# Gated delta attention: the decay matrix built on ScalarE from gate sums that a DMA spreads to all partitions, in place of products on TensorE

## The chip, the cores and the metric

The kernel runs on 8 cores of one Trainium2 chip, the same program on each. The metric is the device time of the slowest core, in microseconds (us). Inside a core, TensorE (PE), VectorE (DVE), ScalarE (ACT) and GpSimd (POOL) each work through their own list of instructions in order, SyncE (SP) issues the DMAs in order, and semaphores tie the lists together.

## The reference, cut to what matters

The kernel computes six layers, each added to `x` and normalised. The change touches the fourth alone, a gated delta rule with 16 heads over 4 sequences of 512 tokens:

```python
def step(S, inp):
    q_t, k_t, v_t, g_t, b_t = inp
    S = S * jnp.exp(g_t)[..., None, None]
    kv_mem = jnp.einsum('bhk,bhkv->bhv', k_t, S)
    delta = (v_t - kv_mem) * b_t[..., None]
    S = S + jnp.einsum('bhk,bhv->bhkv', k_t, delta)
    o_t = jnp.einsum('bhk,bhkv->bhv', q_t, S)
    return (S, o_t)
...
g = -jnp.exp(A_log) * jax.nn.softplus(hidden_states @ W_a + dt_bias)
o = _gated_delta_rule(q, k, v, g, beta)
```

Cut into chunks of 128 tokens, the rule needs in each chunk the matrix D[j, i] = exp(g_{j+1} + ... + g_i) for token j at or before token i: what is left at i of something written at j. With c the running sum of g, that is exp(c_i - c_j).

## The kernel before, in words

`delta_attention` works on pairs: a pair `i` is one head and two of the four sequences, `s` = 0 and 1, each with 4 chunks of 128 tokens; there are 32 pairs. The main loop has 36 iterations and holds three pairs at a time: in iteration `it` pair `a = it` is projected (`project`), convolved and turned (`turn_k`, `gram`, `turn_v`), pair `n = it - 3` has its triangular inverses completed (`off_left`, `off_both`, `double5`, `decayed_left`, `double6`), and pair `r = it - 4` goes through the scan over its chunks (`weigh`, `grow`, `recall`) and its outputs. What stands in each engine's list is written out by hand; there is no scheduler.

The order of the steps on PE in one iteration, as far as it matters here: `project` for the keys of s = 1, `weigh` of chunk 1, `turn_v(a - 1, 1)`, **`decays(n, 0)`**, `grow` of chunk 1, `turn_k(a, 0)` and so on to `turn_k(a, 1)`, `recall` of chunk 3, **`decays(n, 1)`**, `project` for the values of s = 1, `weigh` of chunk 3, `gram(a, 1)`, `off_left` of level 6, in an even iteration `own_queries` and in an odd one `own_gates`, `off_both` of level 6, the outputs.

D is made so: POOL multiplies a triangle of ones by the gates (`gm`, L1839), PE multiplies another triangle by that (L1460, 128x512) and adds -30000 over the masked part of the last 64 columns with a small bfloat16 product (L1462), both in `side_bank`, and ACT takes the exponential (`expo`, L1711) into `d_t`. DVE multiplies the inverse (L1991, L1997, L1999) and the scores (L2009, `p_t`) by it. Two of POOL's `gm` stand inside `solve`, the elimination on 32x32 blocks, after its column 20; the others behind it.

On ACT the two calls of `expo` stand among these steps of one iteration: `off_left` 5 (L1717, `y`), **`expo(n, 0)`**, tap of the values (L1668), `turned_k(a, 1)` (L1680), `key_sums` (L1688), **`expo(n, 1)`**, `delta` of the scan (L1727), `tanh`, `roots` (L1696, with a table load), `off_left` 6 (L1717), then in an even iteration `tap_q` (L1732) and in an odd one `tanh_z` (L1749, with a table load). Further on come `turned_v` (L1704), `rest` of chunk 0 (L1724), the taps of the keys (L1668), `rest` of chunk 1, and `turned_v` for s = 1. One bank, `turn_bank`, takes all the turned keys and values, so `turn_k(a, 0)` waits until ACT has read `turned_v(a - 1, 1)` out of it.

## Time and profile before

| | us |
|---|---|
| median of 3 runs | 2233.33 |
| lowest and highest of them | 2228.08, 2410.09 |
| the profiled execution | 2238.58 |
| its span, slowest core (core 0) | 2237.0 |
| spans of the 8 cores | 2216.8 to 2237.0 |
| PE, DVE, ACT, POOL busy in the span | 1884.8, 1376.1, 1072.0, 718.7 |

The span runs from the first to the last instruction of a core; 1.58 us of the profiled execution lie outside it. The delta stage takes the part from about 910 to 2063 us of core 0's span. "Busy" counts the time in which an engine executes, and an engine may be busy for most of a stretch and still wait for another at the point that sets the pace.

### The profile page before, as it was taken

Reading aid. Unit: us, or ns where it says so; the run is one execution under the profiler, and the core shown is the slowest. Engines: PE = TensorE matmul, PEld = TensorE weight load, DVE = VectorE, ACT = ScalarE, POOL = GpSimd, SP = SyncE. Lnnn points to the kernel's source line nnn. Section 1 sums busy time; section 2 is a strip of 40 time slices with the busy share of each in tenths; the row PEclk is TensorE's granted clock in tenths of the full one; section 3 lists DMA queues with packets and bytes.
Section 4 is the critical chain, followed back from the end, with each engine's and each line's share of the span. In section 5 each row is a group of like instructions: output and inputs, shape, how many; then the busy total and the mean of one; then the engine's idle time right before and its main releaser. Section 6 shows DMA issues by size and latency. Waiting matters only on the chain. (4 is left out here: it accounts for less than half of the span.)

```text
span 2237.0 us, 41593 instructions; the slowest of 8 cores (2216.8 to 2237.0 us)
## 1 busy us (share of the span) xinstructions
PE 1884.8 (84%) x11742; PEld 1127.7 (50%) x11750; DVE 1376.1 (62%) x2878; ACT 1072.0 (48%) x2612; POOL 718.7 (32%) x1256
## 2 busy tenths in 40 slices
PE   6999969988656665687999999999999999977874
PEld 2444424443223332344666666666666666655552
DVE  0544365677557676465777777777777777744235
ACT  1111125655656665464665666666666566533111
POOL 1101101111045655023444544345553344550000
PEclk9999978898868787898999999999999999977887
DMA  7000024100000000111101111111111110112900
GB/s 214 19 19 1 0 71 137 38 29 30 23 1 1 1 1 1 51 36 41 44 12 43 42 40 41 44 23 32 44 37 42 44 44 14 23 23 87 259 1 10
DMA packets 140877, 92.89 MB, mean 42 GB/s; under 512 B 110192, under 2 KB 119536, under 8 KB 137328
## 3 DMA queue, kind: packets, MB, share of 16 engines
q1 hardware_dynamic: 138928, 80.52, 13.6%
q10 hardware_dynamic: 1728, 9.71, 1.5%
q8 instruction: 104, 1.70, 0.3%
q14 instruction: 117, 0.96, 0.1%
HBM read 80.75 MB, written 8.91 MB: 40 GB/s over the span
## 5 line engine op out<-in xcount | busy, mean ns | idle before, releaser
L1413 PE MATMUL bank<-da_x_t,da_weights 128*128 128x512 f32 x1024 | 488.1, 601 | 2.0 <-ACT da_decay_end L1659 1.4
L1860 POOL TENSOR_TENSOR da_outer_product<-da_blocks_inv,da_blocks_in 128x126 f32<-128x126 f32 (+22 forms) x496 | 191.7, 386 | 295.2 <-DMA da_blocks_in<-da_grams 228.4
L1413 PEld LDWEIGHTS bank<-da_x_t,da_weights 128*128 128x128 f32 x1024 | 175.9, 191 | 143.2 <-issue 140.8
L1864 POOL TENSOR_TENSOR da_blocks_inv<-da_blocks_inv,da_outer_product 128x126 f32<-128x126 f32 (+22 forms) x496 | 196.2, 396 | 71.4 <-POOL da_outer_product L1860 0.8
L1928 DVE SCALAR_TENSOR_TENSOR da_k_feat<-bank,da_taps,da_k_feat 128x511 f32<-128x511 f32 (+2 forms) x192 | 143.5, 747 | 30.3 <-ACT da_k_feat L1668 16.6
L1928 DVE SCALAR_TENSOR_TENSOR da_v_feat<-bank,da_taps,da_v_feat 128x511 f32<-128x511 f32 (+2 forms) x192 | 142.9, 744 | 16.8 <-ACT da_v_feat L1668 2.5
L1839 POOL TENSOR_TENSOR da_gm<-squares,da_g_log 128x512 f32<-128x512 f32 x64 | 67.6, 1066 | 245.3 <-PE bank L1462 245.3
L852 PE MATMUL bank<-w_tern,tf_xq_t 128*128 128x352 bf16 x512 | 106.3, 369 | 37.8 <-DVE tf_h L1038 37.8
L529 ACT ACTIVATE xa_probs<-bank,xa_neg_max 128x512 f32<-128x512 f32 x128 | 87.0, 684 | 88.1 <-DVE xa_neg_max L613 85.2
L613 DVE TENSOR_REDUCE xa_neg_max<-bank 128x1 f32<-128x512 f32 x128 | 82.3, 685 | 74.4 <-PE bank L450 74.3
L460 PEld LDWEIGHTS bank<-squares,xa_probs 128*128 128x128 f32 x512 | 61.3, 152 | 92.7 <-issue 92.7
L1724 ACT ACTIVATE da_rest<-bank,da_scales 128x128 f32<-128x128 f32 x192 | 61.3, 370 | 97.0 <-PE bank L1512 96.3
L460 PE MATMUL bank<-squares,xa_probs 128*128 128x128 f32 x512 | 78.9, 302 | 32.6 <-DVE xa_probs_t L625 27.9
L450 PE MATMUL bank<-xa_ctx_tok,xa_x_scaled 64*128 64x512 f32 x256 | 87.4, 769 | 13.9 <-DMA xa_ctx_tok<-ctx_dram 10.7
L429 POOL TENSOR_TENSOR x_tok<-x_tok,xa_mixed 128x512 f32<-128x512 f32 x16 | 20.3, 1266 | 243.6 <-DVE xa_mixed L634 243.6
L852 PEld LDWEIGHTS bank<-w_tern,tf_xq_t 128*128 128x128 bf16 x512 | 53.9, 111 | 85.8 <-issue 52.8
L813 POOL TENSOR_SCALAR tf_h<-tf_h 128x1408 f32<-128x1408 f32 x16 | 79.0, 4936 | 52.4 <-ACT tf_h L945 51.8
L1518 PEld LDWEIGHTS bank<-da_rest,da_k_tok 128*128 128x128 f32 x384 | 56.1, 198 | 70.5 <-issue 70.1
L280 POOL TENSOR_TENSOR la_q_t<-la_q_relu,la_decay_row 128x512 f32<-128x512 f32 x16 | 20.8, 1304 | 208.3 <-ACT la_q_relu L239 92.5
L1475 PE MATMUL bank<-da_t,x_tok 32*32 32x32 f32 (+1 forms) x1536 | 66.7, 205 | 24.2 <-DVE da_t L1971 24.2
L1518 PE MATMUL bank<-da_rest,da_k_tok 128*128 128x128 f32 x384 | 68.3, 301 | 21.7 <-ACT da_rest L1724 20.7
L1674 ACT ACTIVATE da_half_tanh<-da_k_feat 128x512 f32<-128x512 f32 x64 | 40.1, 626 | 91.6 <-DVE da_k_feat L1928 91.5
(343 smaller groups left out, 4238.7 us busy)
## 6 DMA issues: line engine op xcount, KB each, us to landing
da_weights<-qkvz_dram SPq DMA_DIRECT2D x16, 1024.0 KB, 5.1
da_blocks_in<-da_grams SPq DMA_DIRECT2D x32, 256.0 KB, 4.1
raw<-gate_t_dram ACTq DMA_DIRECT2D x4, 1408.0 KB, 15.0
la_x_t<-x_t_dram SPq DMA_DIRECT2D x4, 1024.0 KB, 10.4
x_tok<-x_dram SPq DMA_DIRECT2D x1, 4096.0 KB, 30.9
xa_ctx_tok<-ctx_dram SPq DMA_DIRECT2D x16, 256.0 KB, 2.9
xa_ctx_t<-ctx_tiles_dram SPq DMA_DIRECT2D x16, 256.0 KB, 2.7
da_grams<-x_tok SPq DMA_DIRECT2D x128, 32.0 KB, 1.7
```

What stands on the lines that cost most here:

```text
L450: mm = pe.matmul(score_bank(j, g)[:, :], x_scaled[t % 2][rows, j * P:(j + 1) * P], ctx_tok[t % 2][rows, :], start=True, stop=True)
L460: mm = pe.transpose(turn_bank[g][:, j * P:(j + 1) * P], probs[t % 2][:, g, j, n * P:(n + 1) * P], ident)
L529: act.activation(probs[t % 2][:, g, j, :], score_bank(j, g)[:, :], ACT.Exp, bias=neg_max[t % 2][:, j, g:g + 1], accum_out=total[t % 2][:, ...
L613: dve.tensor_reduce(neg_max[t % 2][:, j, g:g + 1], score_bank(j, g)[:, :], AX.X, ALU.max, negate=True) \
L813: pool.tensor_scalar(h[i % 2][s][:, :], h[i % 2][s][:, :], ROUND - 128.0, ROUND + 127.0, ALU.max, ALU.min) \
L852: mm = pe.matmul(psum[k % 2 * 2 + up][:, 0:CHUNK], xq_t[s][:, c, :], gate_w(c, up, k), start=c == 0, stop=c == KT - 1)
L1413: mm = pe.matmul(project_bank[s][:, :], weights[h % 2][:, c, K + n, :], x_t[:, c, b, :], start=c == 0, stop=c == KT - 1)
L1518: pe.matmul(first[s], k_tok[i % TOKENS][:, s, c, :], rest[s][:, :], start=True, stop=True) \
L1839: pool.tensor_tensor(gm[s][:, :, :], squares[:, C_UPTO, :].unsqueeze(1).to_broadcast([P, C, P]), wide(chunks_of(i, s, g_log), P), ALU.mult ...
L1860: pool.tensor_tensor(product, blocks_inv[:, 0:m, j:j + 1].to_broadcast(shape), blocks_in[:, j:j + 1, after].to_broadcast(shape), ALU.mult) \
L1864: pool.tensor_tensor(blocks_inv[:, 0:m, after], blocks_inv[:, 0:m, after], product, ALU.subtract) \
L1928: dve.scalar_tensor_tensor(conv[:, k:SEQ], project_bank[s][:, 0:SEQ - k], taps[:, h, (K + n) * TAPS + 3 - k:(K + n) * TAPS + 4 - k], conv[ ...
```

## The change

The running sums c are kept (`cum`, a copy on ACT out of the bank from which `decay` is made), turned on PE once, copied by ACT and written by two DMAs to a tensor in DRAM, `sums_dram`. For each pair SP issues one DMA (`rows_of`) that spreads the pair's 8 x 128 sums to all 128 partitions, 4 KB for each, into `diff`, two iterations after the pair has entered. `expo` then consists, for each s, of four activations (one a chunk) max(0, c_j - c_i), with c_j as the bias of the partition, and one exponential of 128x512 with scale -1, all in place in `diff`. The maximum with 0 makes the masked part 1 in place of 0, so `p_t` is multiplied by a triangle of ones in a step of its own on DVE. The products `decays` on PE and `gm` on POOL go, and with them the two small copies `ident_b` and `notyet_b` on ACT. The waits on `side_bank` now stand ahead of the outputs.

```diff
+                def rows_of(i):
+
+                    h, b = at(i, 0)
+                    sp.wait_ge(*dve_scores.now(i - 2, "p_t"))
+                    sp.wait_ge(rows_in, 32 + 16 * i)
+                    sp.dma_start(diff[i % 2][:, :, :, :].rearrange("p s c n -> p (s c) n"),
+                                 sums_dram[h, b * C:(b + S) * C, :].partition_broadcast(P)).then_inc(rows_in, 16)
...
                     if it % 2 == 1 and has(it - 3):
                         inverses_of(it // 2 - 1)
                         inverse_of(it - 3)
+                    if has(it - 2):
+                        rows_of(it - 2)
...
-                    pe.matmul(side_bank[:, :], squares[:, C_AFTER, :], gm[s][:, :, :].rearrange("p c n -> p (c n)"),
-                              start=True, stop=False)
-                    pe.matmul(side_bank[:, C * P - OWN:C * P], ident_b[:, :], notyet_b[:, P - OWN:P], start=False, stop=True) \
-                        .then_inc(*pe_side.step(f"decay{s}"))
...
                     if it == 0:
                         decay_sums()
-                        pe.wait_ge(*act_pre.now(0, "end"))
+                        turn_sums()
+                        pe.wait_ge(*act_pre.now(0, "cum_rows"))
...
+                    pe.wait_ge(*dve_output.now(r - 1, "o"))
+                    pe.wait_ge(*dve_scores.now(min(n, PAIRS) - 1, "p_t"))
+                    pe.wait_ge(*dve_query.now(min(it // 2, H) - 1, "norms"))
                     if has(r):
                         outputs(r)
...
                 def expo(i, s):
-                    act.wait_ge(*pe_side.now(i, f"decay{s}"))
-                    act.wait_ge(*dve_scores.now(i - 1, "p_t"))
-                    act.activation(d_t[s][:, :, :], blocks(side_bank[:, :]), ACT.Exp).then_inc(*act_side.step(f"decay{s}"))
+                    h, b = at(i, s)
+                    if s == 0:
+                        act.wait_ge(rows_in, 32 + 16 * (i + 1))
+                    for c in range(C):
+                        did = act.activation(d_t(i, s)[:, c, :], d_t(i, s)[:, c, :], ACT.Relu, scale=-1.0,
+                                             bias=cum[:, h, b * C + c:b * C + c + 1])
+                    did.then_inc(*act_side.step(f"below{s}"))
+                    act.wait_ge(*act_side.now(i, f"below{s}"))
+                    act.activation(d_t(i, s), d_t(i, s), ACT.Exp, scale=-1.0).then_inc(*act_side.step(f"decay{s}"))
...
-                        if j == DECAYS_AT:
-                            decays(2 * h)
...
+                    did.then_inc(*dve_scores.step("unmasked"))
+                    dve.wait_ge(*dve_scores.now(i, "unmasked"))
+                    dve.tensor_tensor(p_t[i % 2][:, :, :], p_t[i % 2][:, :, :], squares[:, C_UPTO, P - OWN:P].unsqueeze(1)
+                                      .to_broadcast([P, S, OWN]), ALU.mult).then_inc(*dve_scores.step("p_t"))
```

On PE, at the first of the two places in an iteration (before): the products stand between `turn_v` (L1438) and `grow` (L1518), which is followed by `turn_k` (L1423).

```order
L1512 MATMUL bank<-da_rhs,da_u 128x128 x2
L1438 MATMUL bank<-squares,da_v_feat 128x128 x4
L1460 MATMUL bank<-da_gm,squares 128x512
L1462 MATMUL bank<-da_notyet_b,da_ident_b 128x64
L1518 MATMUL bank<-da_rest,da_k_tok 128x128 x2
L1423 MATMUL bank<-squares,da_k_feat 128x128 x4
```

The same place on PE after the change, where `weigh` has the line L1520, `turn_v` L1463, `grow` L1526 and `turn_k` L1448.

```order
L1520 MATMUL bank<-da_rhs,da_u 128x128 x2
L1463 MATMUL bank<-squares,da_v_feat 128x128 x4
L1526 MATMUL bank<-da_rest,da_k_tok 128x128 x2
L1448 MATMUL bank<-squares,da_k_feat 128x128 x4
L1438 MATMUL bank<-da_x_t,da_weights 128x512 x2
```

Nothing has come in between: `grow` and `turn_k` follow directly on `turn_v`.

On ACT, in the middle of an iteration (before): one exponential stands at each place of `expo`.

```order
L1717 ACTIVATE da_y<-bank 32x128 x4
L1711 ACTIVATE da_d_t<-bank 128x512
L1668 ACTIVATE da_v_feat<-bank,da_taps 128x512
L1680 ACTIVATE da_k_tok<-bank 128x512
L1688 ACTIVATE da_squared,da_sums<-da_k_tok 128x128 x4
L1711 ACTIVATE da_d_t<-bank 128x512
L1727 ACTIVATE da_delta<-bank,da_scales 128x128 x2
```

The same place on ACT after the change (`y` is L1730, the tap L1675, `turned_k` L1687, `key_sums` L1695, `delta` L1740).

```order
L1730 ACTIVATE da_y<-bank 32x128 x4
L1720 ACTIVATE da_diff<-da_diff,da_cum 128x128 x4
L1724 ACTIVATE da_diff<-da_diff 128x512
L1675 ACTIVATE da_v_feat<-bank,da_taps 128x512
L1687 ACTIVATE da_k_tok<-bank 128x512
L1695 ACTIVATE da_squared,da_sums<-da_k_tok 128x128 x4
L1720 ACTIVATE da_diff<-da_diff,da_cum 128x128 x4
L1724 ACTIVATE da_diff<-da_diff 128x512
L1740 ACTIVATE da_delta<-bank,da_scales 128x128 x2
```

Each place now holds five activations, and the steps around them keep their order.

## Rows read from the trace of the kernel before

**Rows 1.** Busy time in two stretches, core 0: span, then us (instructions), clock, DMA

```profile
960.00:970.00 10.00, 6.76 (x29) 3.83 (x28) 6.22 (x11) 5.34 (x18) 0.00 (x0) 1.00 0.01 2
...
1300.00:1400.00 100.00, 97.65 (x786) 65.30 (x785) 73.55 (x172) 60.55 (x178) 46.41 (x114) 1.00 0.18 44
```

**Rows 2.** Waits of PE, 1100 to 1900 us: us in total, times, longest

```profile
PE bank L1518 <- ACT da_rest L1724: 12.6, 12, 1.5
PE bank L1423 <- ACT da_v_tok L1704: 6.0, 24, 0.5
```

**Rows 3.** A wait of ACT, the same stretch

```profile
ACT da_squared L1688 <- ACT da_k_tok L1680: 6.7, 25, 0.6
```

**Rows 4.** Timeline of PE, an even iteration: start, length, instruction, [idle before]

```profile
1320.04 1.02 PE L1460 MATMUL bank<-da_gm,squares 128*128 128x512 f32 x2
...
1321.85 0.63 PE L1423 MATMUL bank<-squares,da_k_feat 128*128 128x128 f32 x4 [0.23 <-ACT da_v_tok L1704]
...
1331.17 1.02 PE L1460 MATMUL bank<-da_gm,squares 128*128 128x512 f32 x2
...
1332.06 1.96 PE L1413 MATMUL bank<-da_x_t,da_weights 128*128 128x512 f32 x4
...
1338.36 1.14 PE L1491 MATMUL bank<-da_u,da_y 64*64 64x64 f32 x16
```

**Rows 5.** Timeline of ACT, the same even iteration

```profile
1319.48 0.69 ACT L1668 ACTIVATE da_k_feat<-bank,da_taps 128x512 f32<-128x512 f32 x1 [0.50 <-PE bank L1413]
...
1320.56 1.15 ACT L1704 ACTIVATE da_v_tok<-bank,da_root 128x128 f32<-128x128 f32 x4
...
1328.67 0.60 ACT L1711 ACTIVATE da_d_t<-bank 128x512 f32<-128x512 f32 x1
1329.16 0.68 ACT L1668 ACTIVATE da_v_feat<-bank,da_taps 128x512 f32<-128x512 f32 x1
1331.04 0.60 ACT L1680 ACTIVATE da_k_tok<-bank 128x512 f32<-128x512 f32 x1 [1.19 <-PE bank L1423]
...
1334.34 0.62 ACT L1727 ACTIVATE da_delta<-bank,da_scales 128x128 f32<-128x128 f32 x2 [0.40 <-PE bank L1512]
...
1337.18 0.65 ACT L1717 ACTIVATE da_y<-bank 64x256 f32<-64x256 f32 x2
1338.53 0.47 ACT L1732 ACTIVATE da_conv_q<-bank,da_taps 128x256 f32<-128x256 f32 x1 [0.70 <-PE bank L1543]
```

**Rows 6.** Timeline of ACT, the end of an odd iteration

```profile
1301.70 0.62 ACT L1727 ACTIVATE da_delta<-bank,da_scales 128x128 f32<-128x128 f32 x2 [0.69 <-PE bank L1512]
...
1304.55 0.65 ACT L1717 ACTIVATE da_y<-bank 64x256 f32<-64x256 f32 x2
1305.84 1.28 ACT L1749 ACT_TABLE_LOAD   x1 [0.64 <-PE bank L1553]
```

**Rows 7.** Timeline of PE, the end of the same odd iteration

```profile
1305.62 1.14 PE L1491 MATMUL bank<-da_u,da_y 64*64 64x64 f32 x16
```

**Rows 8.** Groups by line of ACT, 0 to 900 us: count, busy, mean ns, idle

```profile
L254 ACT ACTIVATE la_k_tok<-la_k_lin,la_decay_col 128x512 f32<-128x512 f32 x16 | 11.6, 722 | 46.8 <-DVE la_k_lin L295 46.8
...
L265 ACT ACTIVATE la_std<-la_moments,columns 128x1 f32<-128x1 f32 x16 | 4.7, 295 | 55.8 <-DVE la_moments L326 50.0 <-DVE la_rstd L329 5.8
```

**Rows 9.** Timeline of POOL inside the first solve and inside the last

```profile
1007.56 2.05 POOL L1839 TENSOR_TENSOR da_gm<-squares,da_g_log 128x512 f32<-128x512 f32 x2
...
1994.98 2.23 POOL L1839 TENSOR_TENSOR da_gm<-squares,da_g_log 128x512 f32<-128x512 f32 x2
```

**Rows 10.** Timeline of PE in the first and in the last iterations

```profile
935.34 3.67 PE L1413 MATMUL bank<-da_x_t,da_weights 128*128 128x512 f32 x8 [1.39 <-ACT da_decay_end L1659]
...
2014.89 1.32 PE L1475 MATMUL bank<-da_t,x_tok 32*32 32x32 f32 x32 [9.31 <-DVE da_t L1971]
...
2044.26 1.91 PE L1460 MATMUL bank<-da_gm,squares 128*128 128x512 f32 x2
```

**Rows 11.** DMA issues: KB each, median us from issue to landing

```profile
da_weights<-qkvz_dram SPq DMA_DIRECT2D x16, 1024.0 KB, 5.1
```

More of the change, by code:

```diff
@@ L1270, in inverse, with d_t @@
                 return u_both[i % 2][:, s]
+            def d_t(i, s):
+                return diff[i % 2][:, s]
             def n_t(i, s):
@@ L1398, in decay_sums, with turn_sums @@
                     mm.then_inc(*pe_pre.step("sums"))
-                pe.wait_ge(*act_pre.now(0, "notyet_b"))
+                def turn_sums():
+                    pe.wait_ge(*act_pre.now(0, "end"))
+                    for n in range(2):
+                        mm = pe.transpose(psum[5][:, n * P:(n + 1) * P],
+                                          cum[:, n * H // 2:(n + 1) * H // 2, :].rearrange("p h c -> p (h c)"), ident)
+                    mm.then_inc(*pe_pre.step("turn_cum"))
                 def project(i, s, n, steps):
@@ L1585, in _ @@
                         turn_v(a - 1, 1)
-                    if has(n):
-                        decays(n, 0)
                     scan(r, grow, 1)
@@ L1602, in _ @@
                     scan(r, recall, 3)
-                    if has(n):
-                        decays(n, 1)
                     products(1, 1, 0, 1)
@@ L1629, in _ @@
                     act.sem_inc(*e.start())
-                act.activation(ident_b[:, :], squares[:, C_IDENT, :], ACT.Copy).then_inc(*act_pre.step("ident_b"))
-                act.activation(notyet_b[:, :], squares[:, C_NOTYET, :], ACT.Copy).then_inc(*act_pre.step("notyet_b"))
                 for n in range(0, TILES, 2):
@@ L1655, in decay_sums @@
                     act.wait_ge(*pe_pre.now(0, "sums"))
-                    for dst, src, name in ((decay[:, :, :], psum[4][:, 0:TILES * H], "decay"),
-                                           (gains[:, 1, :, :], psum[4][:, TILES * H:2 * TILES * H], "to_end"),
-                                           (decay_end[:, :, :], psum[5][:, 0:TILES * H], "end")):
-                        act.activation(dst.rearrange("p c h -> p (c h)"), src, ACT.Exp).then_inc(*act_pre.step(name))
+                    for dst, src, func, name in ((decay[:, :, :], psum[4][:, 0:TILES * H], ACT.Exp, "decay"),
+                                                 (cum[:, :, :].rearrange("p h c -> p c h"), psum[4][:, 0:TILES * H], ACT.Copy, "cum"),
+                                                 (gains[:, 1, :, :], psum[4][:, TILES * H:2 * TILES * H], ACT.Exp, "to_end"),
+                                                 (decay_end[:, :, :], psum[5][:, 0:TILES * H], ACT.Exp, "end")):
+                        act.activation(dst, src.rearrange("p (c h) -> p c h", h=H), func).then_inc(*act_pre.step(name))
+                    act.wait_ge(*pe_pre.now(0, "turn_cum"))
+                    act.activation(cum_rows[:, :, :].rearrange("p n t -> p (n t)"), psum[5][:, 0:2 * P], ACT.Copy).then_inc(*act_pre.step("cum_rows"))
                 def tap(i, s, n, name):
@@ L1834, in _ @@
                 pool.wait_ge(*dve_pre.now(0, "g_log"))
-                def decays(i):
-                    for s in range(S):
-                        pool.wait_ge(*pe_side.now(i - 1, f"decay{s}"))
-                        pool.tensor_tensor(gm[s][:, :, :], squares[:, C_UPTO, :].unsqueeze(1).to_broadcast([P, C, P]),
-                                           wide(chunks_of(i, s, g_log), P), ALU.mult).then_inc(*pool_decay.step(f"gm{s}"))
                 def solve(h):
```

50 lines of the change are left out of this document (20 added, 30 removed).

## The prediction

> **What bounds the kernel now.** I read the busy time by stretch first, then PE's waits, then the timeline of one iteration on PE and ACT side by side. In the middle of the delta stage PE is busy for 97.65 of 100 us at a granted clock of 1.00, which is the 2.4 GHz level, with ACT at 60.55, DVE at 73.55 and POOL at 46.41 [rows 1]. Taken alone that says that PE is the bound and that whatever is taken off PE comes back whole. The waits say something finer. PE has few, but they stand at fixed points and nearly all are for ACT: 24 times, once an iteration, `turn_k` waits 0.25 us (6.0 / 24) for ACT's `turned_v`, and in every second iteration `grow` of chunk 0 waits 1.05 us (12.6 / 12) for ACT's `rest` [rows 2]. So PE is full, but ACT arrives just behind it, and a product that goes from ahead of such a point leaves a hole. The question is what stands behind each removed product.
>
> **What leaves PE.** The stretch from the second product of an iteration to the next projection is 1332.06 - 1331.17 = 0.89 us [rows 4]; two a pair, 1.78 us. Over the 29 iterations (3 to 31) in which all three pairs are in flight that is 52 us, if all of it came back.
>
> **The first product, `decays(n, 0)`.** It starts at 1320.04, and `turn_k` at 1321.85, having waited 0.23 us for `turned_v` [rows 4]. On ACT the way there is: the tap of the keys starts at 1319.48, after 0.50 us of waiting for PE's projection, then `rest`, then `turned_v` from 1320.56 for 1.15 us, to 1321.71 [rows 5]. None of these waits for the removed product; they hang on the projection ahead of it. `turn_k` therefore still starts at 1321.85: the 0.89 us become a wait, and the one of 0.23 grows to about 1.1. Gain: 0. What covered the product's cost was this chain on ACT; a shorter one would set up to 0.89 us free.
>
> **The second product, `decays(n, 1)`.** Ahead of the next projection no one is late, so PE runs 0.89 us ahead from 1331.17 on. What comes next from ACT is `y` for `off_both` of level 6. And here the change has made ACT longer.
>
> **What ACT gains.** In place of one exponential come four activations of 128x128 with a bias per partition, a wait for them, and an exponential of the same size. The exponential costs what it did (0.49 us from its start to the next instruction's [rows 5]). Nearest to the four are those of `turned_v`, of the same size and with a factor per partition: 1.15 us for four [rows 5]. The wait of ACT for itself has a row: 6.7 / 25 = 0.27 us [rows 3]. It can also be next to nothing. Extra per `expo`: 1.15 at the low end, 1.42 with the whole wait; I take 1.3. The high end is 2.15: four activations that do not overlap, each at the 0.47 us of one of 128x256 [rows 5], and the wait. A gain is excluded, since the exponential stays.
>
> The Trainium skill ("ScalarE: Activation LUTs", What ACT_TABLE_LOAD costs) states 280 ns + 0.833 ns a column for an activation with a bias pointer and an overlap of about 93 ns; worked out, an estimate of 1.27 us for the four, against the row's 1.15. The same page (Rules for kernel authors) would have a maximum on VectorE and not on ScalarE at all, which speaks against this change. By its figure and the wait of 0.27 the extra would be 1.54 and the sum of this part some 13 us higher.
>
> Now the walk, with 1.3 us at each `expo`.
> - After `expo(n, 0)` ACT used to wait 1.19 us for `turn_k(a, 1)` [rows 5]. That swallows all but 0.11 us.
> - `expo(n, 1)` then adds 1.3, together 1.41. `delta` had waited 0.40 us in the even iteration and 0.69 in the odd one [rows 5, 6] for PE's `weigh`, which comes earlier now. So `delta`, and all behind it, is late by 1.01 and 0.72 us.
> - `y` starts at 1337.18, and PE's `off_both` at 1338.36 [rows 4, 5]. PE can start some 0.5 us after `y` starts (half of its 0.65 for two, and 0.14, which is the distance from the end of `turned_v` to `turn_k`). The slack was 0.68 us; in the odd iteration, 1304.55 to 1305.62 [rows 6, 7], 0.57. So `off_both` starts 0.33 and 0.15 us later than before, though PE's own work would let it start 0.89 us earlier. The second gain is gone too.
> - ACT's next step, `tap_q` or the table load of `tanh_z`, had waited 0.70 and 0.64 us for PE [rows 5, 6]: late by 0.31 and 0.08 us. From there the way goes over DVE, the last taps of the values and `turned_v` to `rest` and to `grow` of chunk 0, where PE waits in every second iteration [rows 2]. That carries the delay into the next iteration.
>
> Two iterations: 0.31 + 0.08 = +0.39 us; times 14.5, **+6 us**. With 1.15 us the same walk gives 0.05 - 0.18 = -0.13, or -2 us in all. With 2.15 us 0.96 remain after the first idle time, and it gives 2.01 + 1.78 = 3.79, or +55.
>
> **The rest of the change.**
> - POOL loses its `gm`, two of them inside each solve. POOL idles much of the time, so this counts only where PE waits for a solve: at the first and the last. 2.05 and 2.23 us [rows 9], and PE does wait there, 9.31 us ahead of the last one's products [rows 10]. **-4 us.** It also gives the inverses some 2 us of room in between.
> - In the last two iterations PE's clock is at its lower level, 1.2 GHz, and the product takes 1.91 us instead of 1.02 [rows 10, 4]. Three of four stand in the path. ACT's two `expo` no longer wait for PE there and run back to back, which costs about 3.6 us beside 5.1 of products ahead of the same `delta`s. I put **-4 us**, between 0 and -5.
> - The start: the sums are copied, turned and copied again ahead of PE's second projection, which now waits 1.39 us for `decay_end` [rows 10]. Two copies of a few tenths (the row of 128x256 has 0.47 [rows 5]), a few transposes (0.63 for four [rows 4]): **+1.5 us**, between 1 and 2.5.
> - DVE gets a product of 128x128 and a wait for `p_t`, about half a us at a point where it then waits for `grow`: 0. If that cover were gone, +0.3 a pair, 10 us.
> - The DMA on SP: `rows_of` waits for `p_t` of the pair two before, done at the end of the iteration ahead, while the `grams_of` queued behind it waits for a step in the middle of this one. So nothing behind it is held up. 512 KB against the 1024 KB that land in 5.1 us [rows 11], an iteration (33 us) ahead of its use: 0. The waits ahead of the outputs are for things that were waited for before: 0.
>
> **Sum.** 6 - 4 - 4 + 1.5 = -0.5 us. The profiled execution took 2238.58 us, its span 2237.0; it stands 5 us over the median of 2233.33. So about 2238 by its own time and **2232 us** by the median: no change. A run of this kernel can tell about 2%, 45 us, from nothing.
>
> **The rivals.**
> - **Half comes back.** If ACT's extra on the way to `y` is hidden (by overlap that the row of `turned_v` lacks, since that reads a bank), the second product's 0.89 us return: 29 x 0.89 = 26, with the ends 2200 us. Against it: it takes an extra of 0.4 us or less. It is likelier in parts: 0.14.
> - **All comes back.** PE is full, as rows 1 say, and the waits were by chance: 52 + 6.5 off, 2175 us. For it speaks the busy share; against it that the waits recur once an iteration [rows 2]. 0.07.
> - **Slower, by table loads.** If the maximum were not in the table that exponential and tanh use, each `expo` would get a load of 1.28 us [rows 6]. The extra is then 2.58, and the walk gives 2.87 + 2.64 = 5.5 us for two iterations, +80, so 2306 us. It decides from an extra of about 2.0 us on. Against it: in the first stage 16 of the same maximum (L254) and 16 square roots (L265) alternate by fours [rows 8] with no idle of ACT that a load would end. 0.06, with the upper end of the extra (over 2 us) in it. The Trainium skill ("ScalarE: Activation LUTs", Table sets: the hidden batching unit) has such cheap functions in every set, which the first stage agrees with.
> - **Slower, by the clock.** PE will wait some 2 us more an iteration. If the granted clock dropped to the lower level for 3 us in each, +1.5 us, 48 in all: 2280. Against it: 960 to 970 us, PE busy for 6.76 of 10, clock 1.00 [rows 1]. 0.05.
> - The forecast has the remaining 0.68.
>
> **The numbers.** Low end 2198: the half gain, the full one left out. High end 2275: the forecast with an extra near its high end (2281), the two slower rivals mostly left out. Faster by over 2%: the full gain and a bit, 0.08. Slower: 0.12. Same: 0.80.
>
> **What would show it.** `turn_k` waits about 1.1 us for `turned_v` in every iteration (24 waits, some 27 us, where there were 6.0); PE waits for `y` ahead of `off_both` by 0.5 to 1.2 us; PE's share drops from 97.65 to about 92%, ACT's rises by some 8 points; 33 us a pair as before; the four maxima take 1.15 us. It is wrong if ACT reaches `turned_v` or `y` earlier by a way that I don't see, or if the row DMA holds up the inverses.

## The result

| | us |
|---|---|
| kernel before, median of 11 runs | 2231.29 |
| kernel after, median of 11 runs (2233.62 to 2340.63) | 2241.26 |
| ratio after to before | 1.0032, 95% interval 1.0019 to 1.0045 |
| the profiled execution after, its span (core 7) | 2235.99, 2234.4 |
| PE, DVE, ACT, POOL busy in that span | 1838.3, 1381.3, 1151.3, 653.9 |

The change costs 0.32%, 7 us: little, but the interval of the ratio leaves out 1. The forecast was -0.5 us. (Some executions are disturbed on one die and stand above the others; the ratios leave them out, so they don't equal the quotient of the medians.) The profiled execution of before, 2238.58 us, happened to be a long one among its fellows, so the two profiled times can't be subtracted. What can be compared is the length of parts of the delta stage, each as the median of the eight cores. I cut it by three events that both programs have: the first projection, the first `recall` and the last projection, the last `recall`.

| median of 8 cores (lowest to highest), us | before | after | forecast | measured |
|---|---|---|---|---|
| start: first projection to first `recall` | 124.8 (124.2 to 128.5) | 128.4 (128.0 to 131.0) | -0.5 | +3.6 |
| middle: to the last projection | 914.5 (914.0 to 915.8) | 917.2 (916.5 to 918.8) | +6 | +2.7 |
| end: to the last `recall` | 91.2 (89.4 to 98.7) | 93.9 (93.6 to 94.8) | -6.2 | +2.7 |

(The forecast is split so: in the start -2 for the first `gm` and +1.5, in the end -2.2 for the last `gm` and -4. The parts add to -0.7, as the prediction rounds the two `gm` to -4.)

**The middle.** The same stretch as in [rows 1], now of core 7.

```profile
1300.00:1400.00 100.00, 92.94 (x751) 62.82 (x749) 76.08 (x178) 66.28 (x197) 47.38 (x119) 1.00 0.22 59
```

Against [rows 1] (core 0 of before) PE has lost 4.7 points of its share and ACT has gained 5.7; the clock is the same, and a pair still takes 33 us. PE's waits, 1100 to 1900 us of core 7, answer to [rows 2]:

```profile
PE bank L1500 <- ACT da_y L1730: 26.0, 24, 1.1
PE bank L1526 <- ACT da_rest L1737: 20.8, 36, 1.3
PE bank L1448 <- ACT da_v_tok L1711: 14.0, 24, 0.7
```

Together 60.8 us, where there were 18.6. The difference over the 24 iterations is 42.2 / 24 = 1.76 us an iteration, and two products took 1.78. What PE was relieved of came back whole as waits for ACT. On ACT, the two calls of `expo` in an even iteration (L1720 the four maxima, L1724 the exponential; compare [rows 5]):

```profile
1320.43 1.27 ACT L1720 ACTIVATE da_diff<-da_diff,da_cum 128x128 f32<-128x128 f32 x4
1321.80 0.63 ACT L1724 ACTIVATE da_diff<-da_diff 128x512 f32<-128x512 f32 x1
...
1325.08 1.26 ACT L1720 ACTIVATE da_diff<-da_diff,da_cum 128x128 f32<-128x128 f32 x4
...
1326.43 0.63 ACT L1724 ACTIVATE da_diff<-da_diff 128x512 f32<-128x512 f32 x1
1326.97 0.61 ACT L1740 ACTIVATE da_delta<-bank,da_scales 128x128 f32<-128x128 f32 x2
...
1329.73 0.65 ACT L1730 ACTIVATE da_y<-bank 64x256 f32<-64x256 f32 x2
```

`delta` (L1740) has no idle time ahead of it any more, where it had 0.40 us. From the start of the maxima to `delta` are 1326.97 - 1325.08 = 1.89 us in place of 0.49, so the extra is 1.40. And PE, at the two products' places of an even iteration:

```profile
1312.32 0.72 PE L1526 MATMUL bank<-da_rest,da_k_tok 128*128 128x128 f32 x4 [0.36 <-ACT da_rest L1737]
1313.61 0.63 PE L1448 MATMUL bank<-squares,da_k_feat 128*128 128x128 f32 x4 [0.57 <-ACT da_v_tok L1711]
...
1330.25 1.11 PE L1500 MATMUL bank<-da_u,da_y 64*64 64x64 f32 x16 [1.03 <-ACT da_y L1730]
...
1363.54 1.11 PE L1500 MATMUL bank<-da_u,da_y 64*64 64x64 f32 x16 [1.14 <-ACT da_y L1730]
```

The first product's time stands as 0.36 + 0.57 us ahead of `grow` and `turn_k`, the second's as 1.03 (1.14 in the odd iteration) ahead of `off_both`.

**The start.** PE of core 5 in iteration 0, first before, then after (L1396 and L1415 are `decay_sums`, L1423 the new `turn_sums`, L1413 and L1438 the second projection):

```profile
916.02 1.53 PE L1396 MATMUL bank<-da_g_log,squares 128*128 128x256 f32 x6 [1.58 <-DVE da_g_log L1907]
918.95 3.67 PE L1413 MATMUL bank<-da_x_t,da_weights 128*128 128x512 f32 x8 [1.39 <-ACT da_decay_end L1659]
```

```profile
912.92 1.53 PE L1415 MATMUL bank<-da_g_log,squares 128*128 128x256 f32 x6 [1.68 <-DVE da_g_log L1911]
916.05 0.41 PE L1423 MATMUL bank<-squares,da_cum 128*128 128x128 f32 x2 [1.60 <-ACT da_decay_end L1664]
917.29 5.37 PE L1438 MATMUL bank<-da_x_t,da_weights 128*128 128x512 f32 x8 [0.84 <-ACT da_k_tok L1666]
```

From the sums to the projection: 2.93 us before, 4.37 after, +1.44 and as forecast (1.5). But the eight products themselves take 5.37 us in place of 3.67, since the granted clock fell, and that is 1.70 us more. The clock falls at this place on all eight cores of after, and on none of before.

```profile
915.00:920.00 5.00, 3.12 (x6) 1.51 (x7) 2.78 (x5) 1.87 (x5) 0.00 (x0) 0.78 0.13 30
920.00:925.00 5.00, 4.46 (x13) 1.83 (x12) 2.08 (x4) 3.20 (x4) 0.00 (x0) 0.88 0.00 0
```

These are windows of after, core 5 (span, busy PE, weight loads, DVE, ACT, POOL, then the clock, DMA). Between 1.00 and 0.50 a window holds some of both levels, 2.4 and 1.2 GHz. Before, all windows from 910 to 930 had 1.00. After, the clock falls a second time near 950 us (0.85 from 945 to 950 and 0.81 from 950 to 955 on this core, 1.00 in both windows before).

**The end.** The same columns, core 5, 2020 to 2050 us; first before, then after:

```profile
2020.00:2030.00 10.00, 8.81 (x103) 6.86 (x103) 5.44 (x17) 2.71 (x8) 0.00 (x0) 0.66 0.52 191
2030.00:2040.00 10.00, 8.74 (x71) 6.49 (x69) 5.00 (x15) 3.60 (x12) 0.46 (x1) 1.00 0.01 2
2040.00:2050.00 10.00, 4.68 (x25) 3.20 (x24) 2.33 (x8) 4.55 (x13) 0.45 (x1) 0.84 0.00 0
```

```profile
2020.00:2030.00 10.00, 8.60 (x102) 7.23 (x101) 5.43 (x17) 5.91 (x18) 0.00 (x0) 0.50 0.26 94
2030.00:2040.00 10.00, 9.46 (x58) 8.22 (x58) 3.91 (x12) 2.38 (x8) 0.46 (x1) 0.50 0.00 1
2040.00:2050.00 10.00, 8.80 (x35) 6.94 (x34) 2.79 (x8) 2.21 (x6) 0.00 (x0) 0.50 0.01 2
```

With the products in place PE came back to 2.4 GHz for the scan of the last pair; without them it stays at 1.2 GHz from 1970 us on, and it does so to the end of the stage on all eight cores. A step of that scan (`weigh`, L1512 before, L1520 after), before and after:

```profile
2040.23 0.89 PE L1512 MATMUL bank<-da_rhs,da_u 128*128 128x128 f32 x4 [0.17 <-DVE da_rhs L2033]
```

```profile
2043.58 1.20 PE L1520 MATMUL bank<-da_rhs,da_u 128*128 128x128 f32 x4 [0.17 <-DVE da_rhs L2040]
```

1.06 us a step with its wait, and 1.37: ten steps hang on one another in the last pair, 3.1 us.

The cores of before are not alike there. The end can be cut once more, at the products of the last solve (the ones that wait 9.31 us in [rows 10]):

| median of 8 cores (lowest to highest), us | before | after |
|---|---|---|
| last projection to the last solve's products | 47.5 (46.7 to 47.7) | 45.4 (45.2 to 46.3) |
| from there to the last `recall` | 44.2 (41.8 to 51.0) | 48.5 (48.5 on each) |

The first part is 2.1 us shorter, as forecast for the `gm` in the last solve (2.2). The second is 4.3 us longer, and it goes with the clock. Cores 2 and 7 of before take 51.0 us, and there the clock stays low although the products are in place (core 2):

```profile
2004.00:2055.00 51.00, 47.35 (x348) 37.97 (x349) 19.94 (x61) 13.63 (x40) 1.96 (x3) 0.53 0.25 86
```

The other six have the higher clock for part of the way and take 41.8 to 44.8. So at the lower clock on both sides the change saves 2.5 us here (51.0 to 48.5); against the median of the six, 44.0 us, it loses 4.5. The product of 1.91 us that [rows 10] shows at 2044.26 stands in a short stretch of low clock. The windows of its core, core 0 of before:

```profile
2030.00:2040.00 10.00, 8.18 (x60) 6.10 (x59) 4.38 (x14) 2.01 (x7) 0.45 (x1) 0.69 1.03 360
2040.00:2050.00 10.00, 9.35 (x112) 7.25 (x110) 4.73 (x15) 4.16 (x12) 0.00 (x0) 0.83 0.11 41
2050.00:2060.00 10.00, 8.37 (x40) 5.57 (x39) 5.00 (x16) 2.75 (x9) 0.45 (x1) 1.00 0.01 2
```

The Trainium skill ("TensorE: Matmul & The Clock Gate", What's actually happening) says "the default state is throttled, and activity releases the throttle". The trace agrees at the start, where pauses are followed by 0.78. At the end its rows read less simply: on core 5, 9.46 us busy of 10 at 0.50 after, 8.74 of 10 at 1.00 before.

### The profile page after: what moved, and what is told of

Its sections match the earlier page's. It is cut to its first block and busy times, and to the rows that moved or that the text cites. A ratio compares the mean times of both kernels' runs of the same rounds, so it can differ in the third digit from the quotient of the medians.

```text
span 2234.4 us, 41267 instructions; the slowest of 8 cores (2222.4 to 2234.4 us)
## 1 busy us (share of the span) xinstructions
PE 1838.3 (82%) x11560; PEld 1115.7 (50%) x11560; DVE 1381.3 (62%) x2910; ACT 1151.3 (52%) x2868; POOL 653.9 (29%) x1192
## 3 DMA queue, kind: packets, MB, share of 16 engines
q8 instruction: 101, 1.65, 0.3%
## 5 line engine op out<-in xcount | busy, mean ns | idle before, releaser
L1438 PE MATMUL bank<-da_x_t,da_weights 128*128 128x512 f32 x1024 | 492.7, 606 | 1.5 <-ACT da_k_tok L1666 0.8
L1438 PEld LDWEIGHTS bank<-da_x_t,da_weights 128*128 128x128 f32 x1024 | 178.4, 193 | 135.6 <-issue 133.3
L852 PE MATMUL bank<-w_tern,tf_xq_t 128*128 128x352 bf16 x512 | 106.3, 369 | 37.8 <-DVE tf_h L1038 37.8
L1500 PE MATMUL bank<-da_u,da_y 32*32 32x32 f32 (+1 forms) x1536 | 73.3, 208 | 31.6 <-ACT da_y L1730 31.6
L1526 PEld LDWEIGHTS bank<-da_rest,da_k_tok 128*128 128x128 f32 x384 | 59.0, 204 | 73.9 <-issue 73.9
L1526 PE MATMUL bank<-da_rest,da_k_tok 128*128 128x128 f32 x384 | 70.9, 311 | 30.0 <-ACT da_rest L1737 29.5
L1500 PEld LDWEIGHTS bank<-da_u,da_y 32*32 32x32 f32 (+1 forms) x1536 | 66.1, 121 | 40.3 <-issue 40.3
L1484 PE MATMUL bank<-da_t,x_tok 32*32 32x32 f32 (+1 forms) x1536 | 69.3, 209 | 18.5 <-DVE da_t L1975 18.5
```

The costliest lines, as they stand in the source:

```text
L852: mm = pe.matmul(psum[k % 2 * 2 + up][:, 0:CHUNK], xq_t[s][:, c, :], gate_w(c, up, k), start=c == 0, stop=c == KT - 1)
L1438: mm = pe.matmul(project_bank[s][:, :], weights[h % 2][:, c, K + n, :], x_t[:, c, b, :], start=c == 0, stop=c == KT - 1)
L1500: mm = pe.matmul(out[left, C * HP + c * z:C * HP + (c + 1) * z], y[s][right, c, :], u[right, c, right], start=True, stop=True)
L1526: pe.matmul(first[s], k_tok[i % TOKENS][:, s, c, :], rest[s][:, :], start=True, stop=True) \
```

## Experiments

All stage lengths are medians of the eight cores of the profiled execution, beside 124.8, 914.5, 91.2 for before and 128.4, 917.2, 93.9 for after.

**1. The products back, everywhere or at the end alone.** The changed kernel, with a product of the old size (its result unused) where `decays` stood: `fill_both` at both places in iterations 3 to 34, `fill_drain` only in the last three of them (the condition is `it >= PAIRS and has(n)` there).

```diff
+                def filler():
+                    pe.wait_ge(*dve_output.now(r - 1, "o"))
+                    pe.wait_ge(*dve_scores.now(min(n, PAIRS) - 1, "p_t"))
+                    pe.wait_ge(*dve_query.now(min(it // 2, H) - 1, "norms"))
+                    pe.matmul(side_bank[:, :], squares[:, C_AFTER, :], gains..., start=True, stop=True)
...
                         turn_v(a - 1, 1)
+                    if has(n):
+                        filler()
                     scan(r, grow, 1)
...
                     scan(r, recall, 3)
+                    if has(n):
+                        filler()
                     products(1, 1, 0, 1)
```

> The changed kernel with one product of 128x512 float32 added back on TensorE at each of the two places of an iteration where the decay products had stood (iterations 3 to 34; its result is used by nothing, the computation is otherwise whole). Theory A (ScalarE paces the middle of the stage, the products were covered there, and the half clock of the first and last iterations is what made the change slower): the middle does not move, the wait of TensorE for y ahead of off_both falls from 26.0 us (24 times, 1100 to 1900 us) to about 6, the clock of the last iterations comes back, and the kernel gets 3 to 7 us faster than the changed one although it has 57 us more of products: ratio to the kernel before 0.999 to 1.001. Theory B (TensorE is the bound and the change lost its gain elsewhere, in the row DMA or on VectorE): the products cost up to 52 us, ratio up to 1.026.

> The same added product, but only in iterations 32 to 34 (six of them, result unused). Theory A: the granted clock of the last iterations is back at the full level for part of the time, and the stretch from the last projection to the last recall is 91 to 92 us again in place of 94: ratio to the kernel before 1.001 to 1.002, where the changed kernel has 1.0032. Rival (the clock there has another cause, or does not matter since the chain waits for ScalarE and VectorE): that stretch stays at 94 us or grows by the 5 us of the products, ratio 1.003 to 1.005.

Measured: `fill_both` ratio 1.0003 (0.9982 to 1.0025), stage 128.0, 917.2, 91.1. PE's waits, 1100 to 1900 us of core 7:

```profile
PE bank L1526 <- ACT da_rest L1748: 11.9, 12, 1.3
PE bank L1448 <- ACT da_v_tok L1722: 8.7, 24, 0.6
PE bank L1500 <- ACT da_y L1741: 5.3, 24, 0.3
```

52 us of products put back cost the middle 0.0 us: 917.2 both times. The waits give them room, 25.9 us in place of 60.8. So with the maxima on ACT nothing that the change took off PE in the middle was worth anything; that is measured now and no longer inferred. The scan starts of the iterations show it more finely. The table gives the time since the first one, median of the cores, and the differences from before:

```
iteration of the scan   before    after   fill_both
 8                       263.3     +0.6      +0.7
16                       527.7     +1.0      +1.2
24                       791.7     +2.2      +2.2
28                       923.7     +2.4      +2.3
```

The two agree within 0.2 us everywhere, and the loss is spread over the middle at 0.09 us an iteration: it does not depend on what PE has to do. In the end of `fill_both` the clock came back for the last scan on four cores of eight.

`fill_drain`: ratio 1.0003 (0.9993 to 1.0014), stage 128.2, 917.1, **88.8**. With more work on PE the end is 5.1 us shorter. The 91 to 92 us expected were the end of before, without what the `gm` of the last solve gives. Its windows and a step of its last scan, core 5:

```profile
2020.00:2030.00 10.00, 7.93 (x93) 6.25 (x94) 4.04 (x12) 2.78 (x10) 0.00 (x0) 0.82 0.74 272
2030.00:2040.00 10.00, 9.06 (x84) 6.92 (x80) 5.93 (x20) 5.99 (x19) 0.45 (x1) 0.83 0.02 4
2040.00:2050.00 10.00, 6.60 (x40) 5.10 (x40) 3.20 (x11) 2.18 (x8) 0.00 (x0) 1.00 0.00 1
```

```profile
2043.30 0.72 PE L1532 MATMUL bank<-da_state,da_k_feat 128*128 128x128 f32 x4 [0.34 <-DVE da_state L2059]
```

The clock comes back and a step takes 0.72 + 0.34 = 1.06 us again. From the last solve on, the eight cores take 41.4 to 44.4 us (median 43.5) where after had 48.5 on each: the clock rose on all of them. The end is also 2.4 us shorter than before's 91.2: up to the last solve's products 45.4 us in place of 47.5, as in after, and behind them 43.5 in place of 44.2, where the cores of before differ among themselves by more.

**2. The turn of the sums off the start.** `late_turn` puts `turn_sums` and ACT's copy behind PE's `turn_k` and ACT's `key_sums` of the first iteration, and the wait for `cum_rows` into the second.

(PE's list; on ACT the copy moves in the same way.)

```diff
                         decay_sums()
-                        turn_sums()
-                        pe.wait_ge(*act_pre.now(0, "cum_rows"))
+                        pe.wait_ge(*act_pre.now(0, "end"))
...
                         turn_k(a, 0)
+                    if it == 0:
+                        turn_sums()
+                    if it == 1:
+                        pe.wait_ge(*act_pre.now(0, "cum_rows"))
                     products(0, 1, 0, 1)
```

> The changed kernel with the turning of the sums on TensorE and their last copy on ScalarE moved behind the first turn of keys in iteration 0, off the way to the second projection. Theory A: the three waits of 1.68, 1.60 and 0.84 us that brought the clock down at the second projection go back to one of 1.4, the first eight products take 3.67 us instead of 5.37, and the stage's first iterations (first projection to first recall) take 1.5 to 3 us less than 128.4: ratio 1.0020 to 1.0027. Rival (the later idle time for the first solve swallows what is won here): 1.0032, no change.

Measured: ratio 1.0009 (0.9996 to 1.0022), stage **124.8**, 917.0, 94.0. The 3.6 us of the start are back, more than the 1.5 to 3 expected. The second projection, core 5:

```profile
921.52 3.67 PE L1438 MATMUL bank<-da_x_t,da_weights 128*128 128x512 f32 x8 [1.81 <-ACT da_decay_end L1667]
```

Its eight products take 3.67 us again, and on none of the eight cores does the clock fall there. Cut at the first solve's products, the start is 100.6 + 24.3 us before, 102.9 + 25.8 after and 99.2 + 25.7 here. So the turn costs 3.7 us up to the solve. Of these 1.03 are waiting (from the sums to the projection 3.34 us here, 4.37 in after) and 1.70 the clock at the second projection; the rest, in which the second fall of the clock near 950 us lies (1.00 here), was not taken apart. Without the turn that first part is 1.4 us shorter than before: that is what `gm` leaving the solve can have given. The 1.4 to 1.5 us behind the solve belong to the rest of the change.

**3. Without the maxima.** `exp_only` leaves out the four maxima, so that the matrix is not D; the exponential stays.

```diff
-                    for c in range(C):
-                        did = act.activation(d_t(i, s)[:, c, :], d_t(i, s)[:, c, :], ACT.Relu, ...)
-                    did.then_inc(*act_side.step(f"below{s}"))
-                    act.wait_ge(*act_side.now(i, f"below{s}"))
-                    act.activation(d_t(i, s), d_t(i, s), ACT.Exp, scale=-1.0)...
+                    act.activation(d_t(i, s), d_t(i, s), ACT.Exp)...
```

> The changed kernel without the maxima: each expo is one exponential of 128x512 again, on the bare sums (so the decay matrix is not the right one; all else is as it was). Theory A: ScalarE reaches y about 1.4 us an expo earlier, so the wait ahead of off_both goes and the second product's 0.89 us an iteration come back (26 us), while turn_k goes on waiting 0.6 us for turned_v, since nothing on its way has changed: ratio 0.988 to 0.992. Rival 1 (both products come back once ScalarE is shorter): -52 us, ratio 0.978 to 0.982. Rival 2 (something other than ScalarE's extra paces it): within 5 us of the changed kernel, ratio above 1.001.

Measured: ratio 0.9915 (0.990 to 0.993), middle **894.8**. PE's waits on core 3:

```profile
PE bank L1526 <- ACT da_rest L1732: 21.2, 37, 1.3
PE bank L1448 <- ACT da_v_tok L1711: 14.4, 25, 0.7
PE bank L1500 <- ACT da_y L1725: 7.5, 24, 0.6
```

The wait for `y` falls by 18.5 us, the other two stay as they were. 22.4 us return in the middle, 0.77 an iteration, close to one product of 0.89. By the waits it is the second product that the maxima hide, and only the second. The kernel before, with both products and the same exponential, has 914.5: so without the maxima the removal of both is worth 19.7 us, not 52.

**4. `turned_v` earlier.** `v_early` moves PE's `turn_v(a - 1, 1)` ahead of `grow` of chunk 0 and ACT's `turned_v` between the two taps of the keys. `before_v` is the same edit on the kernel before.

```diff
+                    if has(a - 1):
+                        turn_v(a - 1, 1)
                     scan(r, grow, 0)
...
                     scan(r, weigh, 1)
-                    if has(a - 1):
-                        turn_v(a - 1, 1)
...
                         tap(a, 0, 0, "k")
+                    if has(a - 1):
+                        turned_v(a - 1, 1)
+                    if has(a):
                         tanh(a, 0, 0, "k")
                         tap(a, 1, 0, "k")
                     scan(r, weighted, 1)
-                    if has(a - 1):
-                        turned_v(a - 1, 1)
```

> The changed kernel with turn_v(a - 1, 1) on TensorE ahead of grow of chunk 0 (where it waits in every second iteration) and turned_v of it on ScalarE behind the tap of the keys of s = 0 (where ScalarE is idle for 2.8 us), so that turn_k no longer waits for it. Theory A (the first product's 0.89 us are lost to this wait): the wait of 14.0 us goes, and with it 0.5 to 0.7 us an iteration in the middle, 917.2 us to 898 to 903, although y is as late as before: ratio 0.987 to 0.992 to the changed kernel, 0.990 to 0.995 to the kernel before. Rival (ScalarE's way to y sets the pace by itself): less than 5 us come back.

> The kernel before with turn_v early alone (its decay products are all there): the control for the order. Theory A: it can win no more than the 0.25 us an iteration that turn_k waited (7 us) and a part of the 0.5 us of grow of chunk 0: ratio 0.993 to 1.000. Rival (the early turn_v is what wins in the combination, not the removed products): the ratio is as low as that of the changed kernel with it, below 0.992.

Measured: `v_early` ratio 0.9951 (0.9934 to 0.9969), middle **898.8**, with these waits (core 0):

```profile
PE bank L1500 <- ACT da_y L1730: 26.2, 24, 1.1
PE bank L1526 <- ACT da_rest L1737: 23.2, 37, 1.1
PE bank L1463 <- ACT da_v_tok L1711: 1.6, 6, 0.4
```

The wait for `v_tok` is gone, and 18.4 us come back. That looks like the first product, set free. `before_v` says otherwise: ratio 0.9917 (0.9889 to 0.9945), middle **899.2**, 15.3 us off a kernel that still has both products. Its waits, core 0:

```profile
PE bank L1475 <- DVE da_t L1972: 6.6, 6, 1.8
PE bank L1518 <- ACT da_rest L1724: 2.9, 13, 0.2
PE bank L1438 <- ACT da_v_tok L1704: 1.8, 5, 0.5
```

I had expected at most the 7 us of `turn_k`'s wait and a part of `grow`'s, a ratio of 0.993 or more, and missed: the new order closes nearly all of the wait of 1.05 us ahead of `grow` in every second iteration (12.6 us to 2.9). Most of what `v_early` gains is therefore the order's and not the product's: with the order mended the kernel before and the changed one have the same middle, 899.2 and 898.8.

**5. The maxima on POOL.** `pool_max` takes each of the eight as a subtraction and a minimum with 0 in one instruction, s and c in turn, inside the solve (after column 20) and behind it. `combined` adds the edits of `v_early`, `late_turn` and `fill_drain`.

```diff
+                def below(i):
+                    pool.wait_ge(rows_in, 32 + 16 * (i + 1))
+                    for s in range(S):
+                        h, b = at(i, s)
+                        for c in range(C):
+                            did = pool.tensor_scalar(d_t(i, s)[:, c, :], d_t(i, s)[:, c, :],
+                                                     cum[:, h, b * C + c:b * C + c + 1], 0.0, ALU.subtract, ALU.min)
+                        did.then_inc(*pool_below.step(f"below{s}"))
```

> The changed kernel with the maxima moved off ScalarE: GpSimd, which has 50 to 70 of 100 us free, takes min(c_i - c_j, 0) in place, four operations of 128x128 for each s, at the two places where its gm had stood (after column 20 of a solve, and behind the solve). Theory A: ScalarE is as short as in exp_only, so the middle of the stage (first recall to last projection, core median) goes from 917.2 us to about 895, as in exp_only, and only the two operations inside the first and the last solve cost, 2 to 4 us each: ratio to the kernel before 0.991 to 0.995. Rival: GpSimd's work slows VectorE or comes too late for the exponential, and the middle stays above 905.

> All of it together: the maxima on GpSimd, turn_v early, the turning of the sums late, and the added products in iterations 32 to 34. Theory A (the two removed products are held back by two separate waits): both come back, the middle goes from 917.2 us to 872 to 882; with 3.5 us from the start and 4 from the end the ratio to the kernel before is 0.977 to 0.984. Rival (the waits overlap, one hides the other): middle at 890 or more, ratio above 0.987.

Measured: 1.0373 (1.0344 to 1.0403) and 1.0351 (1.0314 to 1.0388), middle 977.7 and 980.3. POOL's group of the maxima and two of PE's waits in `pool_max`, 1100 to 1900 us of core 3:

```profile
L1849 POOL TENSOR_SCALAR da_diff<-da_diff,da_cum 128x128 f32<-128x128 f32 x176 | 128.0, 745 | 98.8 <-DMA da_diff<-da_decay_sums 98.8
```

```profile
PE bank L1485 <- DVE da_t L1982: 35.1, 11, 4.6
...
PE bank L1501 <- ACT da_y L1725: 7.5, 23, 0.6
```

ACT is as free as in `exp_only` (7.5 us of waiting for `y`), but one maximum takes 745 ns, and POOL waits for the row DMA inside the solve, 11 times for 9.0 us, once a head: it asks there for sums that come only when `p_t` of two pairs before is done. The solve is late, and PE waits 3.2 us for it every time. Both expectations fell to their rivals.

**6. All repairs, and the floor.** `after_tuned` is the changed kernel with `v_early`, `late_turn` and `fill_drain`; `exp_only_tuned` is that without the maxima (not D); `before_v_again` repeats `before_v` on the same chip.

> The changed kernel with the three single repairs together: turned_v of s = 1 moved ahead (as in v_early), the turn of the sums moved off the start (as in late_turn), and the product put back in the last three iterations only (as in fill_drain). Theory A (each repair works in a part of the stage of its own, so they add): start 124 to 125 us, middle 897 to 900, end 88 to 90, the ratio 1.0032 - 0.0081 - 0.0023 - 0.0029 = 0.990, equal to the 0.9917 of the kernel before with turned_v moved. Rival B (the parts lean on each other: a start 3.6 us shorter or an earlier projection at the end is met by the solve that comes as late as ever): middle or end longer by what the start gives, ratio 0.992 or more.

> after_tuned without the four maxima (the matrix is then not the reference's; one exponential of 128x512 per expo stays). It is the floor of what the removed products can give: ScalarE has no extra at all. Theory A (two separate covers, turned_v for the first product and y for the second; with both opened all 1.78 us an iteration come back, 52 us over 29 iterations): middle 917 - 52 = 865, and 3 to 4 less for the stall ahead of grow, so 862 to 872, ratio 0.973 to 0.978. Rival B (the next cover, VectorE or the scan, is close behind): middle 880 or more, ratio 0.983 or more.

> The kernel before with turned_v of s = 1 moved ahead, once more, so that the three others stand beside it on the same chip. Ratio 0.989 to 0.994, middle 896 to 902 us, as it had. If after_tuned is below it by more than 0.2% the change, repaired, is worth something on its own; if they are equal the change has no gain with the maxima on ScalarE.

```
                  ratio (95%)                start   middle   end
after_tuned       0.9932 (0.9891 to 0.9972)  124.9   898.8    88.8
before_v_again    0.9933 (0.9908 to 0.9958)  125.1   898.9    91.1
exp_only_tuned    0.9828 (0.9790 to 0.9866)  124.7   879.4    89.8
```

The repairs add up by stages: start and end are those of the single ones, the middle that of `v_early`. The ratio expected from that was 0.990, and rival B had 0.992 or more: by the ratio, 0.9932, it is rival B's, though the interval holds both. The changed kernel, mended, equals the mended kernel before. And even with no maxima at all the middle is 879.4, 37.8 us below the changed kernel's 917.2, where the expectation had 52 and more. Against `before_v_again`'s 898.9, the same order with both products, it is 19.5 us, as it was 19.7 in the old order. So in no order tried were the two products worth more than about one; Theory A (862 to 872) missed by 7 us, and something else covers the other. Core 0:

```profile
PE bank L1526 <- ACT da_rest L1748: 23.9, 39, 1.1
PE bank L1500 <- ACT da_y L1741: 7.8, 25, 0.6
```

`grow` waits for ACT's `rest` 39 times for 0.6 us, where `before_v` had 2.9 us in all. That wait may be the third cover; no run opens it.

**7. The maxima on VectorE.** `dve_tuned` is `after_tuned` with the instruction of `pool_max` on VectorE, ahead of `carry` of chunk 2.

```diff
+                    if has(n):
+                        below(n)
                     scan(r, carry, 2)
```

> after_tuned with the maxima on VectorE in place of ScalarE: eight of 128x128 a pair (subtract the column sum, minimum with 0, in one instruction each, in place), put ahead of carry of chunk 2, where VectorE waited 1.38 us for PE's grow in the trace of the changed kernel; the exponential then takes their result as it is. Theory A (ScalarE is what holds the second product, VectorE has room there): an instruction of 128x128 takes 0.2 to 0.3 us, 1.6 to 2.4 us a pair, of which 1.4 lie in the idle time; the wait of PE for y falls from 26 us to about 8 as without the maxima; middle 879 us (exp_only_tuned) plus 1 to 9, so 880 to 888, the ratio 0.984 to 0.988, which would be the fastest kernel here. Rival B (carry and remain behind the eight come later by more than 1 us, and PE waits for VectorE's rhs or state instead): middle 895 or more, ratio 0.991 or more, equal to the kernel before with turned_v moved.

Measured: ratio 0.9938 (0.9907 to 0.9969), middle 899.5: nothing gained on `after_tuned`. Three views of core 3: the eight on DVE, ACT's wait for them and PE's waits, 1100 to 1900 us.

```profile
1331.54 1.65 DVE L2038 TENSOR_SCALAR da_diff<-da_diff,da_cum 128x128 f32<-128x128 f32 x8
```

```profile
ACT da_diff L1735 <- DVE da_diff L2038: 16.1, 24, 1.3
```

```profile
PE bank L1527 <- ACT da_rest L1748: 21.3, 34, 0.8
PE bank L1501 <- ACT da_y L1741: 18.0, 25, 1.0
```

The instructions are cheap, 0.21 us each, where ACT's four take 1.27. The Trainium skill ("ScalarE: Activation LUTs", Rules for kernel authors) wants a maximum there, and as to the price the trace agrees. But ACT now stands 0.67 us an iteration (16.1 / 24) waiting for them, and the wait for `y` falls only from 26.1 to 18.0 us (core 3 of both). Neither rival fits whole: the middle is rival B's, but PE waits for VectorE's `state` 2.1 us in all and for its `rhs` not at all. Why the 8 us that the wait for `y` lost do not show in the middle stays open. An earlier place on VectorE was not tried.

## Why the forecast missed

**What held.** The first product: 0, and in this order `turn_k` is set by ACT's `turned_v`; `exp_only` leaves that wait where it was. But "a shorter one would set up to 0.89 us free" was not borne out: with `turned_v` early the kernels with and without the products have the same middle (899.2 and 898.8), and with the maxima gone too 19.5 us come, one product's worth. The second: covered by `y`, for which PE waited 1.03 and 1.14 us (0.5 to 1.2 forecast), and shown by `exp_only`. PE's share (92.94 for about 92), 33 us a pair, no table load, full clock in the middle, no wait for the row DMA on ACT, and the two `gm` in the first and the last solve (1.4 and 2.1 us for 2.05 and 2.23, read from the lengths up to the solve and not tested alone).

**What was off in size.** The four maxima took 1.27 us and not the 1.15 of the row of `turned_v`; the estimate from the Trainium skill ("ScalarE: Activation LUTs", What ACT_TABLE_LOAD costs), 1.27, is what the trace shows. The extra was 1.40 for 1.3. With 1.40 the same walk gives 0.51 + 0.28 = 0.79 us for two iterations, +11 us, and still the middle lost 2.7 us and not 6: 0.09 us an iteration arrived for the 0.2 forecast. The walk took each delay on at full length over DVE into the next iteration, which was not looked at further. `turn_k` waited 0.58 us and not 1.1: `rest` of chunk 1 stands ahead of it on ACT, so the 0.93 us were split between `grow` and `turn_k`. ACT's share rose by 5.7 points for 8. (Three pairs are in flight in iterations 4 to 31, 28 and not 29; nothing hangs on it.)

**What failed.** Two terms of the sum. "In the last two iterations PE's clock is at its lower level ... I put -4 us" rests on one product's row; the windows of the same core have 0.69, 0.83 and 1.00 from 2030 to 2060 us. The term priced the products at a low clock, with and without them. Where the clock was low with them, on cores 2 and 7, leaving them out does save, 2.5 us; the prediction has 3.6 and 5.1 us for the two sides and does not say how they make 4. On the other cores the products held the clock up for part of the end, and without them it stayed at 1.2 GHz. The term was +5.1 in place of -4 (`fill_drain` against after: 88.8 and 93.9). "The start ... +1.5 us" had its wait right, 1.44 us, and left out that with the pauses that the turn adds the clock falls for the products behind it, 1.70 us; with what comes behind the solve the start lost 3.6 us and not 0.5 less. The rival "slower, by the clock" looked for this effect in the middle, where PE's waits of 1 us left the clock at 1.00, and not at the two ends, where PE has few other things to do. By the measured terms: 3.6 + 2.7 + 2.7 = 9.0 us in the profiled executions, against the 7 us of the ratio.

**What stays open.** It is not settled where the 1.4 us behind the first solve come from; `late_turn` doesn't remove them. The maxima on ACT have a part: `after_tuned` has 25.8 us there, and `dve_tuned`, which differs from it only in where they run, has 24.4, close to before's 24.3. The clock has one too (25.0 us on the two cores of `late_turn` where it was low behind the solve for as long as before, 25.7 or more on the others). Nor is it known how much of the gain of 5.1 us in `fill_drain` is the step time (3.1 in the last pair) and how much other work at the better clock. And a D with one pass on ACT, the sum's bias inside the exponential and no maximum before it (`exp4_tuned`), gave no time: without the maximum the exponential overflows above the diagonal, and 46.5% of the elements of `diff` are not finite.

## What to carry to other kernels

Ask of every removed piece of work what stands behind it, not how busy its engine is: here 52 us of products on an engine 98% busy were worth 0.0, at most 20 once the work that replaced them was left out, and moving one step up in the lists, with no work removed, was worth 15. Where PE is sparse, at a stage's start and end, its work can also hold its clock, so price such an edit at both clock levels, and read the level from windows of several cores and not from one row. And test the removal backwards: put the work back as a dummy and see whether the time moves.

## What the hardware showed

- Pauses of 1.68, 1.60 and 0.84 us close together on PE (with 1.53 and 0.41 us of work between them) were followed by a granted clock of 0.78 and 0.88; in the kernel before, 1.58 and 1.39 us at the same place were not (1.00), and in `late_turn` 1.68 and 1.81 us were not (1.00). In the middle a pause of 1.03 us and two shorter ones in every iteration left it at 1.00.
- PE can be busy for 9.46 of 10 us and stay at 0.50. The kernel before ran the last 51 us of the stage at a mean clock of 0.53 on two cores; the same work took 41.8 to 44.8 us on the other six, in the same execution (0.77 on core 5).
- One subtraction and minimum on 128x128 float32 with a factor per partition: 0.21 us on VectorE (1.65 for eight), 0.75 us on GpSimd. On ScalarE the maximum, as an activation with a bias per partition, took 0.32 us (1.27 for four).
